# Reordered fill and a folded tail in a fused attention and mixture-of-experts kernel

### What does this kernel compute?

```python
x = x + attention_along_rows(layernorm(x))   # q, k have 8 channels, v has 64; softmax over 32 keys
t = x.reshape(16, 1024, 64)
xf = layernorm(t).reshape(-1, 64)
probs = softmax(xf @ gate_w + gate_b)        # 8 experts
cw = the two largest probs of each token, zero elsewhere
for e in range(8):
    h = gelu(xf @ W1[e] + b1[e])             # 64 -> 128
    acc = acc + cw[:, e] * (h @ W2[e] + b2[e])
x = t + acc
```

### What was edited?

The steps before the loop are put in another order on all four engines. On VectorE image 1's sum of squares, variance and second norm and image 2's softmax sum move out of the chain that makes the routing weights of image 0. On TensorE the numbers of identity products between the steps change. For the last image the last pair's product goes into ps_h and not ps_y, VectorE weights it in two chunks, one of GpSimd's adds goes to VectorE and two are left out, and TensorE multiplies the weighted pair and acc with two stacked identities (fold), which transposes them, adds their halves and sums both in PSUM; one VectorE add for each chunk then goes to the residual.

```diff
 
-KEEP_START = 16
+KEEP_START = 18
 ADDS = CHUNKS * (EPAIRS - 1)
 X_LOADS = ((0, 1), (1, 2), (2, 4), (4, IMAGES))
...
@@ -116,6 +120,7 @@
         b2_col = sb("b2_col", [P, EPAIRS])
         minus_half = sb("minus_half", [P, TILES])
         rank = sb("rank", [P, EXPERTS])
+        fold = sb("fold", [P, CH])
 
 
         resid = sb("resid", [P, IMAGES, TILES, CH])
...
@@ -289,6 +295,7 @@
             for t in (q_t, *k_t, probs_t):
                 pool.memset(t[:, :, :], 0.0).then_inc(const_ready, 1)
             pool.wait_ge(const_ready, CONSTANTS)
+            pool.tensor_tensor(fold[:, :], ident[:, 0:CH], ident[:, CH:P], ALU.add).then_inc(fold_ready, 1)
             pool.wait_ge(early_loaded, 16 * EARLY_DMAS)
 
             def center(n, img):
@@ -327,8 +334,12 @@
                                    ALU.mult).then_inc(probs_ready, 1)
 
             def pair_added(img, pair):
-                wait(pool, y_weighted, EPAIRS * img.m + pair + 1)
-                for half in range(CHUNKS):
+                halves = CHUNKS
+                if is_last(img) and pair >= EPAIRS - 2:
+                    halves = EPAIRS - 1 - pair
+                if halves > 0:
+                    wait(pool, y_weighted, EPAIRS * img.m + pair + 1)
+                for half in range(halves):
                     at = slice(half * CHUNK, (half + 1) * CHUNK)
                     wait(pool, gy_added, ADDS * img.m + CHUNKS * (pair - 1) + half - 1)
                     pool.tensor_tensor(acc[img.par][:, at], acc[img.par][:, at], gy[:, pair % 2, at], ALU.add)\
@@ -371,29 +382,29 @@
             center(0, i2)
             bias(i0)
             probabilities(i0)
+            bias(i1)
             inverse_root(0, i2)
-            bias(i1)
+            probabilities(i1)
             first_norm(i2)
             center(0, i3)
-            probabilities(i1)
             center(1, i0)
+            bias(i2)
             inverse_root(1, i0)
             inverse_root(0, i3)
-            bias(i2)
+            first_norm(i3)
+            center(0, i4)
+            probabilities(i2)
+            center(1, i1)
             bias(i3)
-            first_norm(i3)
-            probabilities(i2)
-            center(0, i4)
-            center(1, i1)
-            bias(i4)
             inverse_root(1, i1)
             inverse_root(0, i4)
             first_norm(i4)
+            center(1, i2)
             center(0, i5)
-            bias(i5)
-            center(1, i2)
+            bias(i4)
             probabilities(i3)
             inverse_root(1, i2)
+            bias(i5)
             pair_added(i0, 1)
             iterations(pool, body)
 
@@ -500,8 +511,8 @@
             score_exp(i0)
             square(0, i2)
             queries_and_keys(i1)
+            score_exp(i1)
             z_copied(i0)
-            score_exp(i1)
             first_norm_copied(i2)
             square(0, i3)
             square(1, i0)
@@ -509,24 +520,24 @@
             z_copied(i1)
             second_norm_copied(i0)
             score_exp(i2)
+            square(0, i4)
+            first_norm_copied(i3)
             gate_exps(i0)
             hidden(i0, 0)
-            first_norm_copied(i3)
+            square(1, i1)
             hidden(i0, 1)
-            square(1, i1)
             queries_and_keys(i3)
             z_copied(i2)
-            square(0, i4)
             hidden(i0, 2)
+            hidden(i0, 3)
             second_norm_copied(i1)
-            hidden(i0, 3)
             hidden(i0, 4)
             score_exp(i3)
             gate_exps(i1)
+            first_norm_copied(i4)
+            square(1, i2)
             hidden(i0, 5)
-            first_norm_copied(i4)
             hidden(i0, 6)
-            square(1, i2)
             hidden(i0, 7)
             square(0, i5)
             queries_and_keys(i4)
@@ -718,6 +729,27 @@
                 dve.wait_ge(const_ready, CONSTANTS)
                 wait(dve, resid_done, img.m + 1)
                 norm_sum(1, img)
+
+            def last_pair_weighted(img):
+                pair = EPAIRS - 1
+                wait(dve, gy_added, ADDS * img.m + CHUNKS)
+                wait(dve, cw_loaded[img.par][pair], 32 * (img.half + 1))
+                for n in range(CHUNKS):
+                    at = slice(n * CHUNK, (n + 1) * CHUNK)
+                    wait(dve, mm2_done, EPAIRS * img.m + pair + n + 1)
+                    nc.vector.scalar_tensor_tensor(gy[:, pair % 2, at], ps_h[:, 0, at], b2_col[:, pair:pair + 1],
+                                                   cw_all[img.par][:, pair, at], ALU.add, ALU.mult)\
+                      .then_inc(tail_weighted, 1)
+                at = slice(CHUNK, TOKENS)
+                wait(dve, y_weighted, EPAIRS * img.m + pair)
+                nc.vector.tensor_tensor(acc[img.par][:, at], acc[img.par][:, at], gy[:, (pair - 1) % 2, at], ALU.add)\
+                  .then_inc(tail_added, 1)
+
+            def output_folded(img, n):
+                t = resid[:, img.m, n:TILES:CHUNKS, :]
+                wait(dve, y_done, CHUNKS * img.m + n + 1)
+                nc.vector.tensor_tensor(t, (zb, za)[n][:, 0:HALF_TILES * CH].rearrange("p (t c) -> p t c", c=CH), t, ALU.add)\
+                  .then_inc(y_read, 1)
 
             def weighted(img, pair):
                 wait(dve, mm2_done, EPAIRS * img.m + pair + 1)
@@ -772,42 +804,50 @@
                         run(second_choice, b)
                         if z.exists():
                             norm_var(1, z, LN2_EPS)
-                        run(output_first, y, 0)
+                        if is_last(y):
+                            output_folded(y, 0)
+                            output_folded(y, 1)
+                        else:
+                            run(output_first, y, 0)
                         run(both_choices, b)
-                        run(output_second, y, 0)
+                        if not is_last(y):
+                            run(output_second, y, 0)
                     if stage == 3:
                         run(gate_weights, b)
                         run(probs_by_key, s)
                         run(weights_by_expert, b, Img(base, off))
                         run(second_norm, z)
-                        run(output_first, y, 1)
-                        run(output_second, y, 1)
+                        if not is_last(y):
+                            run(output_first, y, 1)
+                            run(output_second, y, 1)
                     c, pair = second_product(stage, base, off)
-                    if c.exists():
+                    if is_last(c) and pair == EPAIRS - 1:
+                        last_pair_weighted(c)
+                    elif c.exists():
                         weighted(c, pair)
 
             i0, i1, i2, i3, i4, i5 = (Img(0, m) for m in range(6))
             first_sum(i0)
             norm_mean(0, i0)
+            first_sum(i1)
+            norm_mean(0, i1)
             norm_squares(0, i0)
             norm_var(0, i0, LN1_EPS)
-            first_sum(i1)
-            norm_mean(0, i1)
             first_sum(i2)
+            norm_mean(0, i2)
             norm_squares(0, i1)
             norm_var(0, i1, LN1_EPS)
+            first_sum(i3)
             score_max(i0)
-            norm_mean(0, i2)
             score_shift(i0)
             score_sum(i0)
             score_inverse(i0)
             norm_squares(0, i2)
+            norm_mean(0, i3)
             norm_var(0, i2, LN1_EPS)
             probs_by_key(i0)
             score_max(i1)
             score_shift(i1)
-            first_sum(i3)
-            norm_mean(0, i3)
             score_sum(i1)
             score_inverse(i1)
             attention_added(i0)
@@ -818,64 +858,64 @@
             norm_var(1, i0, LN2_EPS)
             norm_squares(0, i3)
             first_sum(i4)
+            norm_var(0, i3, LN1_EPS)
             norm_mean(0, i4)
-            norm_var(0, i3, LN1_EPS)
             second_norm(i0)
             score_max(i2)
+            score_shift(i2)
             first_sum(i5)
-            score_shift(i2)
+            score_sum(i2)
+            score_inverse(i2)
             gate_logits(i0)
             gate_max(i0)
             gate_shift(i0)
-            score_sum(i2)
             first_ranks(i0)
+            attention_added(i1)
             first_rank(i0)
-            score_inverse(i2)
-            attention_added(i1)
+            second_sum(i1)
             first_choice(i0)
-            second_sum(i1)
             norm_mean(1, i1)
             without_first(i0)
-            probs_by_key(i2)
-            norm_squares(1, i1)
-            norm_var(1, i1, LN2_EPS)
             rest_maximum(i0)
             second_all(i0)
             second_ranks(i0)
+            probs_by_key(i2)
             second_rank(i0)
             second_choice(i0)
             both_choices(i0)
-            second_norm(i1)
             gate_weights(i0)
             weights_by_expert(i0, Img(0, -1))
+            norm_squares(1, i1)
+            norm_var(1, i1, LN2_EPS)
```

(92 more changed lines are left out.)

### What did one profiled run look like?

One profiled execution on the slowest core, in us unless ns is written; L12 is line 12 of the kernel. 1 busy time (PEld: TensorE's weight loads), 2 busy tenths in 40 slices (PEclk: granted clock), 3 DMA queues, 4 the chain that ended last, 5 costly groups with the idle time before them and its releaser, 6 DMA issues.

```text
span 397.9 us, 8958 instructions
## 1 busy us (share of the span) xinstructions
PE 370.2 (93%) x2928; PEld 175.7 (44%) x2928; DVE 308.7 (78%) x704; ACT 258.2 (65%) x320; POOL 255.2 (64%) x231
## 2 busy tenths in 40 slices
PE   5588959999999999999999999999999999999982
PEld 5366433434444453535445454435453444443331
DVE  2367849978998979797988989797979687868442
ACT  1444975666768767676767787676767575757430
POOL 5767556767667686777677675867775445463533
PEclk9989998999999999999999999999999999999996
DMA  5990063173609090735437190917364361946651
GB/s 112 174 218 11 3 138 77 47 170 105 138 21 222 4 228 11 167 72 138 103 79 161 37 203 3 208 31 168 75 139 103 86 157 33 209 110 133 156 113 26
DMA packets 43946, 43.69 MB, mean 110 GB/s; under 512 B 31632, under 2 KB 35728, under 8 KB 43920
## 3 DMA queue, kind: packets, MB, share of 16 engines
q1 hardware_dynamic: 42736, 43.06, 48.5%
q10 hardware_dynamic: 1184, 0.30, 0.3%
HBM read 38.62 MB, written 4.72 MB: 109 GB/s over the span
## 4 chain that ended last, share of the span: by engine, by line
PE 64%; DVE 14%; issue 11%; DMA 3%; POOL 3%; ACT 1%; SPq 1%; DVEq 1%; POOLq 0%
PE ps_y L890 22%; PE ps_h L890 22%; PE za L890 8%; PE zb L890 6%; PE za L922 3%; DVE gy L733 2%; POOL rstd L306 2%; DVE probs_t L693 2%; PE zb L961 1%; DMA cw_all<-cw_rows 1%; DMA cw_rows<-cw_t 1%; DVE xn L699 1%; DMA resid<-in_x 1%; PE zb L928 1%; DVE resid L714 1%
## 5 line engine op out<-in xcount | busy, mean ns | idle before, releaser
L416 ACT ACTIVATE h<-ps_h,b_col 128x1024 f32<-128x1024 f32 x128 | 138.3, 1110 | 95.6 <-PE ps_h L890 95.5
L334 POOL TENSOR_TENSOR acc<-acc,gy 128x512 f32<-128x512 f32 x96 | 120.8, 1280 | 64.8 <-DVE gy L733 64.7
L890 PE MATMUL ps_y<-h,w_sb 128*64 128x512 f32 x512 | 124.9, 608 | 7.1 <-DVE acc L733 5.0
L890 PE MATMUL ps_h<-x2t,w_sb 64*128 64x512 f32 x512 | 128.7, 618 | 0.7 <-ACT h L416 0.7
L733 DVE SCALAR_TENSOR_TENSOR gy<-ps_y,b_col,cw_all 128x1024 f32<-128x1024 f32 x48 | 61.4, 1279 | 22.7 <-PE ps_y L890 22.5
L890 PEld LDWEIGHTS ps_h<-x2t,w_sb 64*128 64x128 f32 x512 | 43.9, 187 | 71.4 <-issue 64.9
L306 POOL TENSOR_TENSOR rstd<-var,minus_half 128x8 f32<-128x8 f32 x32 | 52.6, 1645 | 32.7 <-DVE var L563 32.7
L890 PEld LDWEIGHTS ps_y<-h,w_sb 128*64 128x64 f32 x512 | 31.8, 136 | 56.1 <-issue 50.5
L299 POOL TENSOR_TENSOR xc<-resid,mean 128x512 f32<-128x512 f32 x32 | 33.0, 1043 | 26.2 <-DVE mean L552 13.7
L693 DVE STREAM_TRANSPOSE probs_t<-probs 32x256 f32<-32x256 f32 x64 | 27.8, 434 | 0.7
L733 DVE SCALAR_TENSOR_TENSOR acc<-ps_y,b_col,cw_all 128x1024 f32<-128x1024 f32 x16 | 20.5, 1283 | 8.9 <-issue 3.9
(11 more groups left out here) (67 smaller groups left out, 455.4 us busy)
## 6 DMA issues: line engine op xcount, KB each, us to landing
cw_all<-cw_rows SPq DMA_DIRECT2D x128, 256.0 KB, 5.8
out<-resid SPq DMA_DIRECT2D x15, 256.0 KB, 6.6
cw_rows<-cw_t SPq DMA_DIRECT2D x64, 8.0 KB, 1.4
w_sb<-in_L_ffn_W SPq DMA_DIRECT2D x3, 256.0 KB, 5.3
resid<-in_x SPq DMA_DIRECT2D x1, 512.0 KB, 4.7
resid<-in_x SPq DMA_DIRECT2D x1, 256.0 KB, 4.2
resid<-in_x ACTq DMA_DIRECT2D x1, 256.0 KB, 4.6
out<-resid SPq DMA_DIRECT2D x2, 128.0 KB, 2.0
```

The costliest lines, as they stand in the source:

```text
L334: pool.tensor_tensor(acc[img.par][:, at], acc[img.par][:, at], gy[:, pair % 2, at], ALU.add)\
L416: nc.scalar.activation(h[:, slot, :], ps_h[:, slot % 2, :], ACT.Gelu, bias=b1_col[:, e:e + 1])\
L890: return nc.tensor.matmul(*args, start=True, stop=True)
```

### What were the times without the change?

| | |
|---|---|
| median of three runs | 399.32 us (397.67 to 399.44) |
| the profiled execution | 399.73 us, its span 397.9 us |
| busy over the span | PE 93%, DVE 78%, ACT 65%, POOL 64% |
| wide query and key product, image 0 and image 1 (PE) | 1.12 and 2.05 us |
| pair products of pair 0 and pair 1, image 0 (PE) | 1.89 and 3.13 us |
| hidden products of slots 6 and 7, image 0 (PE) | 1.13 and 1.58 us |
| DVE, image 2's softmax sum and inverse, image 1's variance | 0.41, 0.19 and 0.17 us |
| DVE, first weighting of image 0 | starts at 57.77 us |
| ACT busy in the stretch 40 to 50 us | 9.60 of 10 us |
| POOL, the last two adds into acc, together | 2.49 us, from 390.01 us |

### Did it help?

The kernel now needs 0.84% less time.

The change takes 395.81 us (median of five runs, 394.25 to 396.58) against 398.5 for the kernel before (five runs, 397.67 to 399.44). The ratio is 0.9916, with a 95% interval of 0.9889 to 0.9943. Of its five runs the two at 394.25 and 394.51 had a mean granted clock of 0.996 and 0.995, and the other three one of 0.991.

The account below looks back on a forecast made before the run. The prediction took TensorE's hidden and pair products to bound the steady part, unchanged, with gains only at the two ends where TensorE waits: 399.3 - 4.7 (fill) - 5.3 (tail) = 389.3 us, range 385.5 to 393.5.

Parts of the forecast that it names:

- 4.7 from the fill: Steps before the loop: routing steps moved, clock and shorter idle give 5.5 us, of which 4.7 was taken to survive.
- 5.3 from the tail: Last image's end: no wait before the last pair product, halves weighted, fewer adds, folds; 5.3 us, all on the path.
- 0.9 us at image 1's wide product: Fill, TensorE: 2.05 us at a lowered clock against 1.12 for image 0's; identity products in the gaps give back 0.9.
- 1.7 at a pair product and a hidden product: Fill, after the 4.26 us idle: products of 3.13 against 1.89 and 1.58 against 1.13; shorter idle gives perhaps 1.7 us.
- 2.9 us for the steps moved out of image 0's routing: Fill, VectorE: image 1's sum of squares, variance, second norm and image 2's softmax sum and inverse moved out, about 2.9 us.
- The product did start without the wait: Tail, TensorE: last pair product loses its 1.48 us wait, starts near 385.2 and ends near 387.1.
- both halves were weighted: Tail, VectorE: the full weighting of 1.28 us becomes two halves of about 0.7 us each.
- the second add ran beside GpSimd's: Tail: in place of two GpSimd adds of 2.49 us together, one add runs on VectorE beside GpSimd's.
- two folds: Tail: two folds and two adds of 0.42 us, replacing two transposes with two VectorE adds each, end near 390.2.
- The forecast's end of 390.2 us: Tail: folds and adds were to end near 390.2 us, against 395.52 before; the store behind unchanged.
- The direction, faster: Whole kernel: faster with chance 0.96, within 0.5% 0.02, slower 0.02.

Follow-up runs that it names:

- the tail alone: Kernel before with only the change's tail, its fill order and identity products left as before: 395.94 us, ratio 0.9904.
- the fill alone: Kernel after with the old tail; fill order and identity products as in the change: 398.08 us, ratio 0.9964.
- the three of the new order: The change with the old identity products, 393.74 us; also with five more in the gap, 392.81; also with image 0's first weighting moved ahead, 392.97.

### Why was the prediction wrong by two thirds of the gain?

It forecast 10.0 us, 4.7 from the fill and 5.3 from the tail. The change measured 395.81 against 398.5 us, 2.7 us by the medians and 3.3 by the ratio. With the tail alone the kernel took 395.94 us against 399.6 (ratio 0.9904), with the fill alone 398.08 (0.9964): 3.8 and 1.4 us by the ratios. With the new order, the old identity products and five more in the gap where the clock had fallen it took 392.81 us (0.9833), which is 6.7 us less than the kernel before. So about 3.4 us were lost to clock and idle, and the other 3.3 of the forecast 10.0 came in no kernel that was run (estimates from the ratios).

**The main cause: TensorE's clock fell at another idle, and the resized identity products took time and gave none back.** The prediction counted slow products of the old trace as time to be won: 0.9 us at image 1's wide product from more identity products, and 1.7 at a pair product and a hidden product behind the long idle. In the change's trace all three run at full speed (1.12, 1.94 and 1.13 us). But behind an idle of 1.10 us the first pair product of image 1 took 3.63 us where 1.94 is usual, at 0.83 of the full clock over the stretch from 70 to 80 us, and with the fill alone it took 3.31. With five identity products in that idle it took 1.94, the granted clock of the stretch was 1.00 and the kernel took 393.04 us (ratio 0.9842): 2.8 to 3.0 us less than the change. That the clock can be kept up there, and what it gives, is shown; why it fell there is not, since with the old identity products an idle of 1.10 us at the same place was followed by a pair product of 1.94.

The other loss is smaller. In the change TensorE stood still for 1.57 us ahead of image 0's z product, 1.51 of them after the scores were ready at 23.75 us; with the old identity products it started 0.06 us after them. That kernel took 393.74 us (ratio 0.9856 against the change's 0.9916), about 2 us less; the two intervals, 0.9820 to 0.9892 and 0.9889 to 0.9943, overlap by 0.0003. At equal granted clock the two kernels differ by about 0.5 us only. So the idle cost about 0.5 us, and the rest goes with the clock; whether the old products are what kept it up more often, four runs against five do not show.

**A slow stretch of one execution was priced as a property of the kernel.** The wide product of 2.05 us, at the lower clock, stood in the one profile of the kernel before. With the tail alone, whose fill is that of the kernel before, it took 1.12, and with the new order and the old identity products 1.12 again, so the new products gave nothing there. The clock of the kernel before varies from run to run (0.978 to 0.991 over 13 runs), and its fill was slow near 19 us in one profile and not in the other. The slow pair product after the long idle did come back, 3.13 and 3.68 us in these two profiles, and with the shorter idle it took 1.94, but the clock then fell at another place, near 76 us.

**The routing of image 0 was sped up by less than forecast, and behind it stood VectorE's work for image 1.** The prediction took 2.9 us for the steps moved out of image 0's routing. From its first step to the transpose of the routing weights it became 10.53 - 8.55 = 2.0 us shorter. Two small steps took 0.79 and 1.19 us where 0.23 is usual, and a third 0.52; the old order had one of 1.13. That is 0.9 us more of stretched steps in the new order, about what is missing. The transpose itself started 1.7 us earlier, at 46.32 for 48.05 us. The long idle before pair product 1 of image 0 fell by 3.4 us, from 4.26 to 0.87, but the product started only 0.96 us earlier: the idle between 40 and 50 us grew by 1.5 us (TensorE's work there fell from 9.34 to 7.88 of 10 us), and image 4's query and key product, 1.1 us, now stands ahead of it.

With VectorE's first weighting of image 0 put 1.34 us earlier, to 54.29, where its weights had already landed, the kernel stayed the same (392.97 for 392.81 us). The steps that left image 0's routing still have to be done: in the kernel of 392.81 us VectorE is busy 9.79 of 10 us between 60 and 70 us, and the chain that ended last runs through its steps there, image 1's routing among them. After that the first weighting of image 1 waits for its weights until 78.21 us, and TensorE's own work ends at the same time as that weighting. No run moved image 1's routing, so which of the two would hold the fill next is open. Pair product 1 of image 1 started at 79.64 us there, 3.5 us before the 83.14 of the kernel before. By run times that fill is worth 6.7 - 3.8 = 2.9 us, give or take 1.6 by the two intervals. So even with nothing lost to idle and clock, 4.7 would have been too much.

**In the tail the mechanism was right and one term too small.** The product did start without the wait, both halves were weighted and the second add ran beside GpSimd's as forecast. But from the end of the second weighting to the end of the last output add the forecast allowed 2.4 us (387.1 + 0.7 = 387.8, to 390.2), and 3.7 passed (386.34 to 390.04). The term that was too small is the folds. The forecast counted two folds; each has two parts, one for the weighted pair and one for acc, and each part is eight instructions for four tiles and takes about 0.9 us. A transpose of four tiles takes 0.66 in four instructions at the full clock. The four parts in a row kept TensorE busy for 3.76 of the 4.00 us from 385.7 to 389.7. The forecast's end of 390.2 us looks met by the 390.04 of the trace only because the fill had moved everything 1.5 us ahead. Part of what the tail did give is clock: in the old one the transposes stood behind idles of 2.72 and 1.07 us and took 1.12 and 1.09 us for 0.66, at a granted clock of 0.56 over the last 8 us.

The direction, faster, was right. The two parts measured alone, 3.8 and 1.4 us, come to more than the 2.7 us of the medians or the 3.3 of the ratio. The intervals are wide enough for that (2.4 to 5.3, 0.2 to 2.6, and 2.3 to 4.4 for both), and the change's runs fall 2 us apart with the clock.

### What carries over to other kernels?

Read the granted clock of several executions before a slow matmul is priced: what one profile shows may be chance, and mending one stretch may let the clock fall at the next idle. Compare kernels at equal granted clock before a difference is put down to something else. Filler products are instructions too: five in the one idle behind which the clock fell were worth 2.8 us, and sixteen more spread over the fill gave nothing that the runs show. When a wait of some microseconds ahead of image 0's step is removed, look at the same step of image 1: its start tells what the fill can really give. Steps moved out of one chain are still work for their engine, and in a fixed order the idle may only move.

### What did the runs show of the hardware?

**An idle of TensorE with its inputs ready.** The stop before image 0's z product came in the three profiles with the new identity products: the product started 1.51 us after the scores were ready in the change, 1.24 with five more products in the gap and 0.80 with the fill alone. In these a single packet of the instruction queue falls at about 21.6 to 22.4 us; in the five with the old numbers in the gaps and at the start (the kernel before, with the new tail alone, and the three of the new order) at 23.2 to 24.0, and there is no such stop. With eleven more products at the start it falls at 23.6 to 24.0, and the z product came 0.59 us late at 26.74. In all four late cases TensorE resumed some 3 us after the packet, while the image loads kept the DMA engines full: 215 to 220 GB/s from 20 to 30 us. This fits instructions that had not arrived yet. The profile does not say whose packet it is, and no run took the loads away, so that cause is not shown. The Trainium skill, page "Runtime: NRT & Kernel Launch", section "Instruction fetch mechanics", says that instructions are streamed in by DMA in blocks of 16 KiB and that the cost of crossing into a new block is mostly hidden. The packet of 0.02 MB agrees with the size; whether its cost was hidden here is what no run shows.

**Small VectorE steps stretched by GpSimd.** The step of 1.19 us at 41.95 has a GpSimd add beside it:

```profile
40.79 1.04 POOL L306 TENSOR_TENSOR xc<-resid,mean 128x512 f32<-128x512 f32 x1 [1.81 <-issue]
41.79 1.26 POOL L318 TENSOR_TENSOR resid<-resid,bv_all 128x512 f32<-128x512 f32 x1
```

VectorE's step ends at 43.14, GpSimd's at 43.05; the one before, of 0.79 us, ends at 41.91 where GpSimd's first one ends at 41.83. The Trainium skill, page "SBUF — State Buffer", section "Who interferes with whom", says that a VectorE instruction with two SBUF inputs contends with a GpSimd instruction that reads SBUF, and that such contention is an exclusive lock. By that rule, the trace agrees: both steps have two SBUF inputs and end within 0.1 us of GpSimd's. The old order's step of 1.13 us ends at 39.16, where GpSimd's norm of 1.04 ends at 39.08. Between 63 and 71 us the same is seen beside the adds into acc, where image 2's second norm takes 1.80 us (0.69 is usual) and three small steps of image 1's routing 1.29, 1.26 and 1.18. So in these traces a new order of the steps also changed how long they took. No run moved these GpSimd steps alone, so what they cost the kernel is open.

**The clock by chance.** With the fill of the kernel before, image 1's wide product ran at the lower clock in the profile of that kernel (2.05 us) and at full clock in that of the new tail alone (1.12). With eleven more products at the very start it took 2.07 us, though TensorE had been busy without a pause for 8.98 us until 13.28 and then, up to that product, had no pause longer than 0.82. The Trainium skill, page "TensorE: Matmul & The Clock Gate", section "What's actually happening", says that the span over which activity is judged runs free of the kernel's start, so that the point of change differs from run to run. The runs here agree in the second part: the kernel with the fill alone had granted clocks of 0.982 and 0.983 at 400.41 and 401.08 us, and of 0.994 and 0.995 at 396.45 and 396.95. What sets the moment is shown by no run.
